# Four networks on a graph: padding edges that name rows in turn, rows with edge bias stored by groups, weights loaded early, and a reordered attention pipeline

## The edit

It has more parts than one. In all: the padding edges name rows 0, 1, 2, ... in turn. The rows with edge bias are added on GpSimd and stored by seven groups inside the third network's node stage, instead of by VectorE at the start of the last edge loop. `eps`, V1, V2 and the small vectors are loaded after the first round of the last edge loop. In the first attention layer L has three buffers, and exponential and fp16 copy are done in halves. In the other three layers edges are loaded, places worked out and sums merged one window earlier; the start of a layer is ordered anew, and the missing pairs of the transposed rows ("heads") are made ahead of the third chunk, not the fifth. Cut to its core:

```diff
-            L = self.sb(ctx, n + "L", [P, 2, NPAD])
+            L = self.sb(ctx, n + "L", [P, 2 if layer else 3, NPAD])
...
+            def buf(w, k):
+
+                return k if layer else w % 3
+
+            def half(h):
+
+                return slice(h * NPAD // shares, (h + 1) * NPAD // shares)
...
-                    wait_pos(sp, exp_ready, w - 1)
+                    wait_pos(sp, exp_ready, w - 1 if layer else shares * (w - 2))
                     sp.sem_inc(sp_tick, 1)
                     wait_pos(sp, count_in, 16 * w)
                     sp.sem_inc(sp_tick, 1)
-                    sp.dma_start(L[:, k, :], table[bass.ds(at(w), 1), :, :]
+                    sp.dma_start(L[:, buf(w, k), :], table[bass.ds(at(w), 1), :, :]
...
                     turn_high(w + 1, 1 - k)
-                    load_edges(w + 1, 1 - k)
+                    if w + 2 < W if isinstance(w, int) else True:
+                        load_edges(w + 2, k)
...
+                load_edges(1, 1)
...
-                load_counts(2, 0)
+                if layer == 0:
+                    load_counts(2, 0)
...
-                            if c == 4 and layer:
+                            if c == 2 and layer:
                                 for j in range(len(late)):
                                     head(j)
-                            if c >= 4 or layer == 0:
-                                need = [j for j, i in enumerate(late) if 2 * i * P < (f + 1) * SC
-                                        and (2 * i + 2) * P > f * SC]
-                                if need or layer:
-                                    pe.wait_ge(t_low, len(late) if layer else need[-1] + 1)
+                            need = [j for j, i in enumerate(late) if 2 * i * P < (f + 1) * SC
+                                    and (2 * i + 2) * P > f * SC]
+                            if need:
+                                pe.wait_ge(t_low, need[-1] + 1)
...
-                    if ahead:
+                    first = isinstance(w, int) and w == 0
+                    if ahead and not first:
                         scores(w + 2)
-                    if layer:
-                        merge(w, k)
+                    if layer and (w + 1 < W if isinstance(w, int) else True):
+                        if first:
+                            merge(0, 0)
+                        merge(w + 1, 1 - k)
                     mix(w, k, turns)
-
-                pe.wait_ge(consts, 2)
+                    if first:
+                        scores(2)
...
-                    nc.scalar.activation(Ex[:], L[:, k, :], ACT.Exp, bias=neg[:, k:k + 1],
-                                         accum_out=den[:, k:k + 1]).then_inc(exp_ready, 1)
-
-                def high(w, k):
-                    act.wait_ge(exp_ready, w + 1)
                     wait_pos(act, turned_in, 32 * (w - 1))
-                    nc.scalar.copy(parts[0][:, k, :], Ex[:]).then_inc(e_high, 1)
+                    for h in range(shares):
+                        nc.scalar.activation(Ex[:, half(h)], L[:, buf(w, k), half(h)], ACT.Exp, bias=neg[:, k:k + 1],
+                                             accum_out=den_of[:, k, h:h + 1]).then_inc(exp_ready, 1)
+                        act.wait_ge(exp_ready, shares * w + h + 1)
+                        nc.scalar.copy(parts[0][:, k, half(h)], Ex[:, half(h)]).then_inc(e_high, 1)
...
-                    totals(w, k)
+                    if isinstance(w, int) and w == 0:
+                        totals(0, 0)
+                    totals(w + 1, 1 - k)
...
+                        if lows_after is not None:
+                            if c == lows_after:
+                                for part in range(LOWS):
+                                    low(w - 1, 1 - k, part)
+                        elif c < LOWS and before:
...
-                    logit(w + 2, k, ahead)
-                    places_part(w + 1, 1 - k)
+                    if layer and isinstance(w, int) and w == 0:
+                        for part in range(LOWS):
+                            low(1, 1, part)
+                        logit(2, 0, ahead, before=False)
+                    else:
+                        logit(w + 2, k, ahead)
+                    places_part(w + 2, k)
...
+                logit(1, 1, True, lows_after=5 if layer else None)
                 places_part(0, 0)
-                logit(1, 1, True)
+                places_part(1, 1)
...
+                sp.dma_start(be[:], io["b_edge"].to_broadcast([P, D])).then_inc(be_in, 16)
+                for g, (w, m) in enumerate(GROUPS):
+                    sp.wait_ge(biased, g + 1)
+                    if g:
+                        sp.wait_ge(self.rows_stored, 16 * g)
+                    sp.dma_start(io["rows3"][w * P:(w + m) * P, :].rearrange("(w p) d -> p w d", p=P),
+                                 XB[:, g % 2, 0:m, :]).then_inc(self.rows_stored, 16)
...
+                def add_edge_bias(g):
+                    w, m = GROUPS[g]
+                    pool.wait_ge(finished, g + 1)
+                    if g >= 2:
+                        pool.wait_ge(self.rows_stored, 16 * (g - 1))
+                    nc.gpsimd.tensor_tensor(XB[:, g % 2, 0:m, :], self.X[:, w:w + m, :],
+                                            be[:].unsqueeze(1).to_broadcast([P, m, D]), ALU.add).then_inc(biased, 1)
...
+                    if g == 2:
+                        pool.wait_ge(be_in, 16)
+                    if g >= 2:
+                        add_edge_bias(g - 2)
+                add_edge_bias(last_group - 1)
+                add_edge_bias(last_group)
...
-                for w in range(0, W, 5):
-                    sp.wait_ge(biased, w + 5)
-                    sp.dma_start(io["rows3"][w * P:(w + 5) * P, :].rearrange("(w p) d -> p w d", p=P),
-                                 XB[:, w:w + 5, :]).then_inc(stored, 16)
...
+                body(0)
+                V1, V2, eps = last["V1"], last["V2"], last["eps"]
+                sp.dma_start(eps[:], io["eps"].to_broadcast([P, 1])).then_inc(self.last_in, 16)
+                sp.dma_start(V1[:], io["V1"].rearrange("(t p) n -> p t n", p=P)).then_inc(self.last_in, 16)
+                sp.dma_start(V2[:], io["V2"].rearrange("(t p) n -> p t n", p=P)).then_inc(self.last_in, 16)
+                for name in ("c1", "c2", "gamma", "beta"):
+                    sp.dma_start(last[name][:], io[name]).then_inc(self.last_in, 16)
+                with sp.Fori(1, ITERS - 1) as i:
+                    body(i)
+                body(ITERS - 1)
...
-                pool.wait_ge(stored, 16 * (W // 5))
+                pool.wait_ge(self.rows_stored, 16 * len(GROUPS))
...
-                dve.wait_ge(once, 32)
-                for_fives(dve, lambda w: nc.vector.tensor_tensor(window(XB, w), window(self.X, w), be[:],
-                                                                 ALU.add).then_inc(biased, 1))
...
-                dve.wait_ge(first_in, 16)
+                dve.wait_ge(self.last_in, 112)
...
-    src_in = np.concatenate([src, np.zeros(spare, src.dtype)])
+    src_in = np.concatenate([src, np.arange(spare, dtype=src.dtype) % N])
```

More of the change, by code:

```diff
@@ L945, in attention @@
         with ExitStack() as ctx:
-            L = self.sb(ctx, n + "L", [P, 2, NPAD])
+            L = self.sb(ctx, n + "L", [P, 2 if layer else 3, NPAD])
             floor, warm = self.sb(ctx, n + "floor", [P, 1]), self.sb(ctx, n + "warm", [P, 1])
             square_out = self.sb(ctx, n + "square_out", [P, 2, D])
[L949 to L955, removed]
+            if layer:
+                attr = self.sb(ctx, n + "attr", [P, 2, TABLES, MUL + 1])
+                ids = self.sb(ctx, n + "ids", [P, 2, TABLES * P], I32)
+                same = self.sb(ctx, n + "same", [P, 2, TABLES, P])
+                first = self.sb(ctx, n + "first", [P, TABLES, P])
+                total = self.sb(ctx, n + "total", [P, 2, TABLES, MUL + 1])
+                earlier, skip, spot = (self.sb(ctx, n + x, [P, 2, TABLES]) for x in ("earlier", "skip", "spot"))
+                place = self.sb(ctx, n + "place", [P, 2, TABLES], I32)
             Ex = self.sb(ctx, n + "E", [P, NPAD])
@@ L959, in attention @@
             mx, neg, den, rden = (self.sb(ctx, n + x, [P, 2]) for x in ("mx", "neg", "den", "rden"))
+            shares, links = (1, 3) if layer else (2, 4)
+            den_of = den.rearrange("p (k h) -> p k h", h=1) if layer else self.sb(ctx, n + "den_of", [P, 2, 2])
             table = self.io["counts"][0:CELLS, :].rearrange("(w p f) o -> w p (f o)", p=P, f=NPAD)
@@ L1054, in store_logs @@
                         sp.dma_start(table[bass.ds(at(w), 1), :, :].rearrange("w p f -> p (w f)"),
-                                     L[:, k, :], max_dma_last_dim=PIECE).then_inc(stored, 16)
+                                     L[:, buf(w, k), :], max_dma_last_dim=PIECE).then_inc(stored, 16)
                 def load_edges(w, k):
@@ L1269, in _ @@
```

(61 more changed lines are left out.)

73 lines of the change are left out of this document (32 added, 41 removed).

## The program it belongs to

```
x = layernorm(x + L0(x))   # messages of gathered rows x[src], weighted by edge attributes, segsum over dst
x = layernorm(x + L1(x))   # four attention layers:
    # h_norm = h * rsqrt(sum(h*h));  logits = beta * dot(h_norm[src], h_norm[dst])
    # alpha = softmax of the logits over the edges of one dst;  h = relu(segsum(alpha * h[src]))
x = layernorm(x + L2(x))   # mean of edge_attr_64 over src, beside x and u[0]; relu(. @ W1 + b1) @ W2 + b2
x = layernorm(x + L3(x)):
    e   = edge_attr_128 @ W_edge + b_edge
    agg = segsum(relu(x[src] + e))
    h   = relu(((1 + eps) * x + agg) @ V1 + c1) @ V2 + c2
    h   = relu(batchnorm(h) * gamma + beta)
```

## The kernel as it stood

| what | us |
|---|---|
| median of 3 runs | 3923.84 (3919.81 to 3924.09) |
| the profiled execution: its time, its span | 3926.71, 3925.0 |
| TensorE, VectorE, GpSimd, ScalarE busy | 3280.0, 2845.7, 2353.5, 1743.7 |
| first attention layer: load of counts issued at | 1058.71, next at 1080.58 |
| same window: logarithm starts, lasts | 1066.03, 2.96 |
| same window: mask; two chunks; maximum; exponential | 3.49; 1.17; 3.49; 2.96 |
| later layers: maximum starts | 1709.06, 1726.65, 1744.25, 1761.84 |
| pair scatters on GpSimd: last one starts, the wait after it | 1507.62, 5.42 |
| edge loop, `h_pre` starts near its end | 3777.30, 3779.58, 3782.31, 3785.53, ... 3821.24, 3824.61 |
| last stage: `eps` waited for by VectorE | 2.88 |

### Its profile

How to read it: one execution, slowest core, us unless ns; L and a number is a source line. 1 busy time by engine, 2 the same in 40 slices (tenths; PEclk the granted TensorE clock), 3 DMA queues, 4 the chain that set the end, 5 groups by cost and what they waited for, 6 DMA issues and landing times. The chain is left out here.

```text
span 3925.0 us, 69236 instructions
## 1 busy us (share of the span) xinstructions
PE 3280.0 (84%) x19240; PEld 2304.6 (59%) x19240; DVE 2845.7 (73%) x6133; ACT 1743.7 (44%) x3200; POOL 2353.5 (60%) x1784
## 2 busy tenths in 40 slices
PE   2899989986487887799996999969999696777776
PEld 1555555656254554577774777747777454555553
DVE  8777777745675775798986898968888366666653
ACT  1777777774454554434333334333333121222224
POOL 2577777776888883155554555545555415777760
PEclk9899999998788888899998999989999798999997
DMA  9833333353798997599996999969999705555571
GB/s 349 257 76 80 74 76 80 74 74 43 168 226 180 223 215 188 143 232 231 231 221 137 224 233 228 219 127 230 228 229 218 143 1 163 159 158 157 158 129 38
DMA packets 1200205, 649.33 MB, mean 165 GB/s; under 512 B 965299, under 2 KB 1160285, under 8 KB 1198493
## 3 DMA queue, kind: packets, MB, share of 16 engines
q1 hardware_dynamic: 1018156, 490.13, 51.6%
q0 software_dynamic: 164816, 130.66, 20.2%
q10 hardware_dynamic: 17056, 26.51, 1.9%
HBM read 371.18 MB, written 112.08 MB: 123 GB/s over the span
## 5 line engine op out<-in xcount | busy, mean ns | idle before, releaser
L1298 POOL DMA_INDIRECT sums<-l_total,l_place x450 | 733.8, 1631 | 649.5 <-issue 327.4
L1141 PE MATMUL ps<-Thi 128*128 128x400 f16 x1600 | 565.9, 354 | 248.8 <-DVE l_L L1339 209.7
L1165 PE MATMUL ps<-Hhi,l_PThi 128*128 128x256 f16 x2500 | 682.1, 273 | 0.9 <-DMA l_PTlo<-l_elo 0.9
L1165 PE MATMUL ps<-Hlo,l_PThi 128*128 128x256 f16 x2500 | 682.0, 273 | 0.0
L1165 PE MATMUL ps<-Hhi,l_PTlo 128*128 128x256 f16 x2500 | 681.9, 273 | 0.0
L533 PE MATMUL ps<-prod,oh 128*128 128x512 f32 x880 | 507.4, 660 | 77.1 <-ACT prod L478 58.3
L1141 PE MATMUL ps<-Tlo,Thi 128*128 128x400 f16 x1600 | 565.4, 353 | 0.0
L298 POOL DMA_INDIRECT counts<-times,cell x280 | 508.6, 1816 | 93.0 <-issue 91.1
L1141 PE MATMUL ps<-Thi,Tlo 128*128 128x400 f16 x1600 | 564.3, 353 | 0.0
L403 POOL DMA_INDIRECT rows<-in_x_blocks,rec x440 | 424.2, 964 | 229.0 <-issue 127.6
L1820 POOL DMA_INDIRECT h_rows<-rows,h_sd x440 | 417.1, 948 | 175.8 <-issue 123.5
(11 more groups left out here) (243 smaller groups left out, 5803.5 us busy)
## 6 DMA issues: line engine op xcount, KB each, us to landing
l_L<-counts SPq DMA_DIRECT2D x100, 1600.0 KB
counts<-l_L SPq DMA_DIRECT2D x25, 1600.0 KB, 6.2
l_ids<-in_ids SPq DMA_DIRECT2D x75, 384.0 KB
h_attr<-in_attr SPq DMA_DIRECT2D x220, 128.0 KB
counts<-zeros ACTq DMA_DIRECT2D x13, 1600.0 KB, 18.1
counts<-zeros SPq DMA_DIRECT2D x12, 1600.0 KB, 27.7
l_attr<-in_attr SPq DMA_DIRECT2D x75, 192.0 KB
sums<-l_total,l_place POOLq DMA_INDIRECT x450
```

The costliest lines, as they stand in the source:

```text
L1141: last = nc.tensor.matmul(ps[:, c % 4, 0:SC], T[a][:, t, q], T[b][:, t, cols], start=(t, a, b) == (0, 0, 0), stop=(t, a) == (1, 1))
L1165: last = nc.tensor.matmul(ps[:, 6 + k, 0:D], PT[a][:, k, t, :], HS[b][:, t, :], start=(t, a, b) == (0, 0, 0), stop=(t, a) == (W - 1, 1))
L1298: pool.indirect_dma_start(out=self.io["sums"], out_offset=bass.IndirectOffsetOnAxis(ap=place[:, k, q:q + 1], axis=0), in_=total[:, k, q, : ...
```

## Forecast, written ahead of the run

Scatters pace the first attention layer until 1516 us, TensorE the later three at 17.6 us a window; gains 14 + 30 + 6 + 13 + 3 + 9 + 2 = 77 us give 3847 us, between 3812 and 3882 us.

## Measured

Run time went down by 1.5%.

The changed kernel takes 3861.5 us (median, 3857.55 to 3866.92), measured beside the kernel before at 3921.82; the ratio is 0.9853 (95% interval 0.9839 to 0.9866), 60 us less. The forecast was 77 us less.

What follows compares the result with a forecast made beforehand.

Steps and rivals of the forecast that it cites:

- the ends of the three later attention layers: Layers 2 to 4: last scatters come about one window earlier, about 10 us a layer goes, 30 us in all.
- the starts of these layers: Layers 2 to 4: the reordered start of each layer may give another 2 us each, 6 us.
- First attention layer: Third L buffer opens the 21.9 us loop; scatters pace until 1516 us, last four or so windows near 18 us: 14 us gained.
- Rows with edge bias by groups: Second to third network: first gather waits only for the last small store and its indices, near 3249: 13 us gained.
- Last weights: Loads of the last weights leave 3 us more.
- Padding: Last 14 edge steps, all naming row 0: spread rows give 9 us; first edge loop 0 to 4, say 2.
- The feared stall: Merge ahead of each mix stalls TensorE 1.2 us in 75 windows, 90 us lost, 3937 us; slower by over 0.2%: 0.03.

## Review

### Why the prediction was right, and where it missed

The forecast was 77 us less, with 3812 to 3882 us as the range; 60 us less were measured, 3861.5 us. In this section "the profiles" are one execution of each kernel.

- **Main cause: the ends of the three later attention layers.** The forecast was that the last scatters of edge sums, which ended behind TensorE's last mix and kept VectorE 14.6 us idle, would come about a window earlier and take 10 us from each layer. The ends became 13.3, 14.5 and 14.5 us shorter, 42.4 us in sum: right, and undersized. With these three layers put back alone, ends and starts, the kernel took 3891.8 us, not 3861.5, and the three layers 22.4 us more in the profiles (ends 41.2 us longer, starts 17.5 shorter); the early heads went back with them and were never tried alone. The forecast had cut a window of 17.6 us to 10 for the scatters' own spacing; 13 to 14.5 us came through. In the Trainium skill, Perfetto Trace Analysis, section DMA Instruction — SWDGE (GPSIMD), the end that the profiler reports for such a DMA is the end of descriptor generation, not of the data; this case's traces agree: where the old end was put back, the last of six scatters lasts 1.57 us, and 5.6 us pass behind it before the next stage begins, with TensorE, VectorE and ScalarE idle for 19.8 us or more. In the changed kernel, too, 5.6 us pass behind it at the second layer's end, which suggests that the scatters' landing still ends this layer, only earlier.

- **The step that failed: the starts of these layers.** The forecast gave the new order 2 us less a layer, 6 in sum, from no row. They became 5.4, 4.0 and 6.1 us longer, 15.5 in sum: 21.5 us off, more than the whole miss of 17 us. Working a window ahead is not free at the start. The places (the rows that the scatters write to) and the merges (TensorE's sums over edges of one node) of two windows must be done before the pipeline is full, and they form a chain: merge 0, its totals copied, six scatters and their landing, places 2, logits 3. In the changed kernel this chain is begun early and TensorE pays: the mix of window 0 starts 38 us into the layer behind merges that waited 10.6 us for places, the scores of window 2 behind it, and VectorE idles 6.6 us for them. With the mix ahead of the merges the starts took about 75 us instead of 77, since the transposes land only at 32 us. With the scores of window 2 ahead of both, they took 78 to 84 us, and VectorE waited 9.8 us for the scatters of window 0 to land; with the old order on all engines and the lead kept, about 80 us and 6.6 us of that wait. Only without the lead did they return to 70 to 72 us. These waits suggest that a third place buffer would free the chain; it was not tried. The whole times of these kernels were 3853.5 us with the mix first, 3872.4 with the scores first and 3871.7 in the old order; the last two are not clear of the changed kernel by their ratios, so the starts are read from the profiles. So the change gives back in filling the pipeline 15.5 of the 42.4 us that it saves in draining it.

- **First attention layer, right in mechanism, and in size in part by luck.** It was forecast that a third buffer opens a loop of 21.9 us a window (the steps named add up to 21.5), that the pair scatters nevertheless hold the layer back, and that 14 us are gained in the last four or so windows: 12.5 us were, but only 7.8 of them over the last four maxima. Windows free of the scatters ran at 19.5 us, not the 18 forecast. The other 5 us lie ahead: the layer began 3.2 us later, while the last maximum held back by the scatters came 2.0 us earlier (1512.5 us against 1514.6). So the layer's 12.5 and the 3.2 lost before it belong together: it ended 9.4 us earlier. With two buffers and all else changed, the layer took 660.2 us against 640.5 and the kernel 3885.3 us; before the change the layer took 653.1, so without the third buffer the rest of the change made it longer.

- **Rows with edge bias by groups, right.** Forecast 13 us, measured 13.7 from the third network's start to the first gather: 170.5 us before, 156.7 after, and 154.7 to 159.1 in the six other kernels with this part. No run put this part back alone; the trace shows the add, the store and their wait gone from the head of the loop. The GpSimd adds of 2.35 us did not lengthen the network (151.0 us to VectorE's last scaling before, 149.3 after).

- **Last weights, right in kind.** Of the 3 us forecast, VectorE's wait of 2.88 us for `eps` is gone, and the stage is 1.8 us shorter. The loads moved into the edge loop coincide with one wait of 2.56 us for a gather there, against 0 to 1.5 us in the eight steps on either side; the loop's first 204 intervals took 510.5 us against 510.8 before all the same, and with row 0 put back and the same loads no wait there is over 2 us.

- **Padding, right in the last loop, undersized; wrong in sign in the first.** The last 15 steps went from 49.7 to 37.2 us: 12.5 us against 9 forecast, which had been taken from a step of 3.2 us where the mean was 3.3 us and the normal one 2.5. With row 0 put back they took 50.6 us and the kernel 3876.4 us, though by its ratio, 0.9869 (0.9842 to 0.9896) against 0.9853 (0.9839 to 0.9866), the whole kernel's loss is not clear of noise. In the first loop 2 us less were forecast, and the first attention layer began 3.2 us later; of eight profiles, the two that name row 0 have 61.9 and 62.6 us for that loop's last 15 steps and the six others 66.0 to 68.2. Why stays open.

Terms: 42.4 - 15.5 + 0.6 for the later layers (36 forecast), 12.5 (14), 13.7 (13), 13.6 with 12.5 of it padding (9), 1.8 (3), and -3.2 (2): 66 us in the profiled pair, 60 in the medians.

The feared stall, that TensorE's merge of the next window would find its totals not yet copied and wait 1.2 us in each of 75 windows, did not come: from the fourth to the last maximum a layer took 369 to 372 us before and 369 to 371 after.

### What to carry to other kernels

Work that trails a pipeline (here scatters behind the last mix) is dear at its end and free in its middle: moving it one step ahead shortens each end by nearly a window, but read the first windows as well, since the lead has to be built there, through buffers that the lead now holds longer. Count a change of order at a pipeline's start as unknown in sign until the chain that ends last there is written down with every buffer it reuses. Padding that names one row can cost more than the real work it follows (3.3 us a step against 2.5 in the last loop here), but not in every loop: the first one ran its last steps 3 to 6 us faster with it.

### What was not expected of the hardware

- In the last 15 steps of the last loop, most of which gather one row of 1 KB again and again, a packet took 0.43 us of an engine's time, with different rows 0.14 us, with the same 1440 packets and 3.93 MB; GpSimd's own instruction lasts 0.95 us in both, so only the landing shows it. The first loop gathers padding from another tensor: between 840 and 890 us its queue's share was 60.8% before and 63.5% after, for 2569 and 2487 packets, no such difference, and its last 15 steps are shorter with one row (61.9 and 62.6 us against 66.0 to 68.2). The cause of the unlike behaviour was not found.
- A mix that began 6 us earlier, right after an idle stretch of TensorE, ran at a granted clock of 0.75 and took 10.65 us busy for its 75 matmuls; the one that came later, behind some merges, had 0.90 and took 9.00 us. Of an earlier start, 1.65 us were so taken back. The 0.75 and 0.90 are means over stretches that hold both levels, 1.2 and 2.4 GHz; the first 24 matmuls of the earlier mix start 0.21 us apart, the rest 0.11, and in the later one the first 10. In the Trainium skill, TensorE: Matmul & The Clock Gate, Part 1 (The HAM clock gate), the array runs at 1.2 GHz when idle or cold and at 2.4 GHz when busy; the lower mean behind the idle stretch agrees with that.
